# Second batch's rotary heads in another bank, no wait between the batches' products

### What does this kernel compute?

```python
def _L2_xattn_ref(query, key, value, mask, Wq, Wk, Wv, Wo):
    q = apply_rope((query @ Wq).reshape(b, t, h, d))
    k = apply_rope((key @ Wk).reshape(b, t, kv_h, d))
    v = (value @ Wv).reshape(b, t, kv_h, d)
    q = q.reshape(b, t, kv_h, g, d)
    logits = jnp.einsum('btkgd,bTkd->bkgtT', q, k).astype(jnp.float32) * ATTN_MULT
    logits = MAX_ATTN_VAL * jnp.tanh(logits / MAX_ATTN_VAL)
    logits = jnp.where(mask[:, :, None, :, :], logits, -1e+30)
    weights = jax.nn.softmax(logits, axis=-1)
    attn = jnp.einsum('bkgtT,bTkd->btkgd', weights, v)
    return attn.reshape(b, t, h * d) @ Wo
...
x = x + _L2_xattn_ref(_layernorm(x), ctx_4096, ctx_4096, mask, Wq, Wk, Wv, Wo)
```

### What does the change do?

The product of the second batch is written to columns 256 to 511 of `pT_ps`, the bank of the turned probabilities, whose columns 0 to 255 alone the rotary layer uses. Each batch has a semaphore of its own in place of the wait between them, and VectorE copies the two batches one after the other. TensorE turns the next probabilities only after the copies of the group before, and ScalarE's copy of them waits for both batches' heads. The other attention layer is as before.

```diff
+    heads_ps = [o_ps, pT_ps if rotary else o_ps]
...
-        s_th, s_mk, s_rot, s_o0 = S("tanh"), S("masked"), S("q_products"), S("heads_first_batch")
+        s_th, s_mk, s_rot, s_ob = S("tanh"), S("masked"), S("q_products"), [S(f"heads_{b}") for b in range(BATCHES)]
...
         def turn_p(g):                     # ScalarE
             cols = 4 * KEYS
             act.wait_ge(s_pt, base + g + 1)
-            if g:
-                act.wait_ge(s_o, base + g)
+            if g and rotary:
+                for b in range(BATCHES):
+                    act.wait_ge(s_ob[b], g)
+            elif g:
+                act.wait_ge(s_o, g)
             act.activation(pT[:, 0:cols], pT_ps[:, 0:cols], ACT.Copy).then_inc(s_pT, 1)
...
         def heads(g):                      # VectorE
-            ve.wait_ge(s_o, base + g + 1)
             if g:
                 ve.wait_ge(s_wo, base + g)
-            src = o_ps[:, :].rearrange("p (b h r) -> p b h r", b=BATCHES, h=HG)
-            ve.tensor_copy(o[:, :, :, :].rearrange("p h b r -> p b h r"), src).then_inc(s_oc, 1)
+            if rotary:
+
+                for b in range(BATCHES):
+                    ve.wait_ge(s_ob[b], g + 1)
+                    last = ve.tensor_copy(o[:, :, b, :], heads_ps[b][:, b * 256:(b + 1) * 256].rearrange("p (h r) -> p h r", h=HG))
+            else:
+                ve.wait_ge(s_o, base + g + 1)
+                src = o_ps[:, :].rearrange("p (b h r) -> p b h r", b=BATCHES, h=HG)
+                last = ve.tensor_copy(o[:, :, :, :].rearrange("p h b r -> p b h r"), src)
+            last.then_inc(s_oc, 1)
             beside.vector_heads(ve, g)
...
             if g:                          # TensorE, turn_p
                 pe.wait_ge(s_pT, base + g)
+                if rotary:
+                    pe.wait_ge(s_oc, base + g)
...
             for b in range(BATCHES):       # TensorE, heads
                 r = slice(b * C, (b + 1) * C)
                 lhs, rhs = (v[r, g % 2, 0, :], pT[r, 0:256]) if rotary else (values[:, g, b, :], pT[:, b * 256:(b + 1) * 256])
-                if rotary and b:
-
-                    pe.wait_ge(s_o0, g + 1)
-                last = pe.matmul(o_ps[:, b * 256:(b + 1) * 256], lhs, rhs, start=True, stop=True)
-                if rotary and b == 0:
-                    last.then_inc(s_o0, 1)
-            last.then_inc(s_o, 1)
+                last = pe.matmul(heads_ps[b][:, b * 256:(b + 1) * 256], lhs, rhs, start=True, stop=True)
+                if rotary:
+                    last.then_inc(s_ob[b], 1)
+            if not rotary:
+                last.then_inc(s_o, 1)
```

### What did one profiled run look like?

One profiled execution on the slowest core, in us unless ns is written; L12 is line 12 of the kernel. 1 busy time (PEld: TensorE's weight loads), 2 busy tenths in 40 slices (PEclk: granted clock), 3 DMA queues, 4 the chain that ended last, 5 costly groups with the idle time before them and its releaser, 6 DMA issues.

```text
span 398.0 us, 4749 instructions; the slowest of 8 cores (389.9 to 398.0 us)
## 1 busy us (share of the span) xinstructions
PE 329.3 (83%) x1535; PEld 212.8 (53%) x1535; DVE 215.8 (54%) x635; ACT 124.9 (31%) x339; POOL 97.8 (25%) x118
## 2 busy tenths in 40 slices
PE   0698798758599999997689899999998799349994
PEld 0598556345356656554345455565554566238771
DVE  6747571233865565653473244354335688465774
ACT  3454212024234323332011212122123466206552
POOL 2241215010221001110002332221124198003452
PEclk9999689869699999999999899999999899857997
DMA  7999997983358799998457889999995663000000
GB/s 191 224 295 337 330 271 142 223 218 113 53 124 244 159 260 284 287 239 226 134 142 224 216 229 259 318 272 282 295 306 164 224 177 110 0 0 2 2 2 26
DMA packets 26067, 75.64 MB, mean 190 GB/s; under 512 B 3326, under 2 KB 4122, under 8 KB 26036
## 3 DMA queue, kind: packets, MB, share of 16 engines
q1 hardware_dynamic: 17712, 56.39, 45.7%
q0 software_dynamic: 6080, 15.29, 20.6%
q10 hardware_dynamic: 2244, 3.59, 3.3%
HBM read 78.61 MB, written 0.32 MB: 198 GB/s over the span
## 4 chain that ended last, share of the span: by engine, by line
PE 67%; DVE 15%; ACT 6%; issue 5%; POOL 3%; ACTq 2%; DMA 1%; DVEq 0%
PE bank L1161 14%; PE bank L1272 14%; PE bank L1189 6%; PE bank L1261 4%; PE bank L1233 4%; PE bank L718 3%; PE bank L912 2%; ACTq L1711 2%; PE bank L1202 2%; DVE sb_f_gate L1796 2%; ACT sb_qT L1771 2%; PE bank L1247 2%; PE bank L748 1%; PE bank L706 1%; PE bank L54 1%
## 5 line engine op out<-in xcount | busy, mean ns | idle before, releaser
L1161 PE MATMUL bank<-sb_weights,sb_x_normed_turned 128*128 128x512 f32 x128 | 64.4, 635 | 0.7 <-ACT sb_x_normed_turned L318 0.7
L1272 PE MATMUL bank<-sb_weights,sb_heads 128*128 128x512 f32 x128 | 57.7, 594 | 0.8 <-DVE sb_heads L1147 0.8
L945 POOL TENSOR_TENSOR sb_probs<-sb_probs,sb_a_rtotal 128x256 f32<-128x256 f32 (+1 forms) x16 | 10.7, 670 | 143.2 <-DVE sb_a_rtotal L1138 143.2
L1272 PEld LDWEIGHTS bank<-sb_weights,sb_heads 128*128 128x128 f32 x128 | 23.1, 190 | 24.1 <-issue 22.9
L1161 PEld LDWEIGHTS bank<-sb_weights,sb_x_normed_turned 128*128 128x128 f32 x128 | 23.8, 202 | 20.8 <-issue 19.6
L1013 ACT ACTIVATE sb_qT<-bank 128x512 f32<-128x512 f32 x16 | 9.6, 597 | 71.6 <-PE bank L1202 71.6
L1147 DVE COPY sb_heads<-bank 128x512 f32<-128x512 f32 x16 | 11.1, 691 | 32.8 <-PE bank L1261 32.8
L232 POOL TENSOR_TENSOR sb_weights_low<-sb_weights,sb_weights_high 128x384 fp32r<-128x384 f32 (+2 forms) x18 | 23.3, 1317 | 15.7 <-ACT sb_weights_high L224 15.5
L1822 PEld LDWEIGHTS bank<-sb_f_x_part,sb_wide_weights 128*128 128x128 bf16 x336 | 22.3, 106 | 7.4 <-issue 3.6
L1822 PE MATMUL bank<-sb_f_x_part,sb_wide_weights 128*128 128x128 bf16 x336 | 23.4, 234 | 0.7 <-ACT sb_f_x_part L1760 0.7
L232 DVE TENSOR_TENSOR sb_weights_low<-sb_weights,sb_weights_high 128x640 fp32r<-128x640 f32 (+2 forms) x18 | 20.0, 1134 | 4.5 <-ACT sb_weights_high L224 4.0
(11 more groups left out here) (269 smaller groups left out, 633.7 us busy)
## 6 DMA issues: line engine op xcount, KB each, us to landing
sb_weights<-in_a_w SPq DMA_DIRECT2D x72, 512.0 KB, 9.6
sb_wide_weights<-in_a_w SPq DMA_DIRECT2D x8, 512.0 KB, 12.8
sb_wide_weights<-in_f_down POOLq DMA_DIRECT2D x7, 512.0 KB, 11.1
sb_wide_weights<-f_minus_down_zeros POOLq DMA_DIRECT2D x7, 512.0 KB, 12.8
sb_wide_weights<-in_f_gate_up POOLq DMA_DIRECT2D x7, 512.0 KB, 9.8
sb_wide_weights<-f_minus_gate_up_zeros POOLq DMA_DIRECT2D x7, 512.0 KB, 10.8
sb_weights<-in_f_down SPq DMA_DIRECT2D x5, 512.0 KB, 6.1
sb_weights<-in_f_gate SPq DMA_DIRECT2D x4, 512.0 KB, 5.5
```

The costliest lines, as they stand in the source:

```text
L1161: last = pe.matmul(q_ps[g][:, :], m.xT[:, k, :], w[:, i * D:(i + 1) * D], start=(k == 0), stop=(k == KT - 1))
L1272: last = pe.matmul(y_ps[:, :], o[:, h, :, :].rearrange("p b r -> p (b r)"), w[:, c], start=(g == 0 and h == 0), stop=(g == G - 1 and h == ...
```

### What were the times without the change?

| | |
|---|---|
| time, median of 3 | 399.95 us (399.46 to 400.95) |
| the profiled execution | 399.99 us; span of its slowest core 398.0 us |
| span of the cores | 389.9 to 398.0 us |
| granted clock of the cores | 0.930 to 0.947 |
| busy over the span | PE 83%, PEld 53%, DVE 54%, ACT 31%, POOL 25% |
| chain that ended last | PE 67%, DVE 15%, ACT 6%, issue 5% |
| of it, heads L1261 | 4% (both attention layers) |

### What was predicted before the run?

The prediction took TensorE to bound the rotary layer; 3.7 to 4.1 us from the ended waits plus a small part of up to 1.7 us from overlap made 399.95 - 4.2 = 395.8 us, between 393.5 and 398.2.

### Faster or slower?

New time over old: 0.9904, so faster.

| | before | changed |
|---|---|---|
| ratio to before | 1 | 0.9904 (0.9878 to 0.9931) |
| mean span of a core | 394.6 us (74 cores) | 391.6 us (179 cores) |

0.9904 x 399.95 us is 396.1 us, 3.85 us less, against 395.8 us forecast. The mean spans pool the executions of each kernel on several chips.

A forecast was written before the change was run, and what follows sets the result against it.

The forecast's parts named there:

- TensorE sets the pace: Rotary layer, 222 to 303 us: the chain of waits is almost only products, TensorE busy 11.74 of every 11.80 us.
- all eight pairs lie on the path: Rotary layer's products for the heads: all eight pairs count in the kernel's time, so at least 3.7 to 4.1 us go.
- the pair without the wait is four streams of 0.216 us: Products for the heads: 1.38 us per group should become about 0.87 us without the wait, 0.51 less.
- the two products may overlap: Second batch's first stream under the first batch's second: another 0.2 us per pair, up to 1.7 us, only a small part counted.
- the sum: Total saving forecast for the rotary layer's eight pairs: 4.2 us, from the ended wait and a small part of the overlap.
- the added copies are off the path: VectorE's two copies instead of one (0.69 us before) are covered by the next group's products, adding nothing.
- The strongest way to the other side: Rotary layer: DMA engines, already busy at 306 GB/s, make TensorE wait for weights, giving 399.3 us; chance 0.15 for within 0.5%.

### Why was the prediction right in its time, and wrong in its terms?

The kernel became 0.96% faster (0.9878 to 0.9931 of before), because TensorE, which sets the pace of the rotary layer, no longer waits between the two batches' products of the heads, and because without the wait the two products run at the same time. With that wait alone put back into the changed kernel, the pair took 1.38 us again, a group 11.78 us, and the layer's eight groups 80.7 us, as before the change; with the change the pair takes 0.63 us, a group 11.04 us and the eight groups 75.5 to 78.2 us.

- That TensorE sets the pace, and that all eight pairs lie on the path: right. 11.79 - 11.04 = 0.75 us is just what the pair lost, 1.38 - 0.63.
- That the pair without the wait is four streams of 0.216 us, as in products of 128 rows, and so the wait costs 0.51 us: right only for such products. With both products over all 128 partitions and no wait, the pair took 0.86 us, four streams one after the other. But the products here have 64 rows. In the trace before, the starts of the pair's streams and of the step behind it lie 0.32, 0.43, 0.32 and 0.31 us apart, together the 1.38 us, and only the 0.43 is over the wait. A kernel with 64 rows, no wait and no overlap was not run; by these rows it would take an estimated 1.26 us, so that the wait alone would be worth 0.12 us of a pair.
- That the two products may overlap, counted as next to nothing: this term was mis-sized. The products use different halves of the array's rows, and now different banks. Their first streams start within 0.01 us of each other and so do their second ones, 0.32 us later, and the pair fell to 0.63 us in every group. The saving in a group was 0.75 us and not the 0.53 us of the sum (4.2 / 8); over the layer it is 6.0 us and not 4.2. The Trainium skill ("TensorE: Matmul & The Clock Gate", Part 3: Packing small matmuls) says that products whose rows lie in different row groups run at the same time; the trace agrees, as the starts show.
- The gain is large because the kernel before was slow there, not because half the rows are a good shape. Two products of 128 rows in a row, filled up with zeros, gave a group of 11.12 us, only 0.08 us longer. The pair itself is 0.23 us longer so (0.86 us), but the step behind it, which loads weights over all rows, takes 0.44 us instead of 0.59, since behind products of 128 rows its weights start to load 0.22 us before they are needed, and behind products of 64 rows not before. That step took 0.59 us before the change too, so against the old kernel all of the 0.75 us counts.
- That the added copies are off the path: right for seven groups. In the last one they are not. From the start of the last pair to the layer's residual sum every core took 6.01 us before, and four of six cores took 5.65 us after (the others 5.35 and 6.12): VectorE's two copies (0.76 us) and then its three splits of the next layer's weights (4.17 us) now release the sum on most cores, where TensorE's last projection did before. So about half of the last pair's 0.75 us is lost there.
- The strongest way to the other side, transfers that no longer keep up: it happened in part. TensorE waited up to 1.5 us on a core for weights and up to 1.6 us for GpSimd's sum of the queries, which stood behind a wait for a transfer; in the kernel before such waits were 0.4 and 0.3 us, on one core each. Without the seven accumulating transfers that run beside, these waits were gone and the eight groups took 74.7 us on every undisturbed core, where they take 76.8 us on average with them. The kernel before lost only 0.2 us in this way, so about 1.9 us of the gain were given back. The sum held nothing for it.

So the forecast of 4.2 us came out at 3.85 us because errors nearly cancel, which is luck: 1.8 us too little for the pairs, against 1.9 us given back to waits and 0.4 us in the last group that were not in the sum. These measured terms add up to 6.0 - 1.9 - 0.4 = 3.7 us.

What stays open: the given back time is bound to the seven transfers, but not split between late weights and GpSimd's order, in which issuing them is work too. With GpSimd's wait moved one group later, the wait for the sum vanished and waits for weights of 0.9 and 1.6 us stood on the two cores that could be read.

### What carries over to other kernels?

A wait between two short products on the engine that sets the pace can cost more than its idle time in the profile (0.46 us a time here): where the two use different rows and banks, the second runs beside the first once the wait is gone, and the pair gained 0.75 us. Price such products by streams of the same number of rows (0.32 us here, and not the 0.216 us of full rows), and look at the step behind them, too: filling them up to all rows was almost as fast. Before such a gain is added up, look at what must keep up with the shorter step: where the transfer engines are already busy all the time, run both kernels without the side traffic, and compare the stage on cores with the same clock; the difference shows what will be given back. The last repetition of a step needs its own look, as what follows it may release the next stage.

### What did the runs show of the hardware?

- Two float32 products with 64 rows of contraction and 256 columns, on different halves of the rows and into different banks, take 0.63 us together, where one alone, with the wait behind it, takes 0.64 us: the second was free.
- Streams of 256 columns start 0.216 us apart in float32 products of 128 rows, and 0.32 us apart within one of 64 rows.
- Turning four blocks of 128x128 took 0.59 us behind products of 64 rows and 0.44 us behind products of 128 rows. The trace shows when the turn's first weights start to load: 0.22 us before their product, under the stream in front, behind 128 rows (242.18 against 242.40 us), and together with it behind 64 rows (252.12 us both). The Trainium skill ("TensorE: Matmul & The Clock Gate", Part 3: Packing small matmuls) says that a weight load runs under a product in flight only when their row groups differ. The trace does not agree with that sentence: behind 128 rows the load uses the same rows as the stream that it runs under. The same section lets a load for the background weight buffer be pulled ahead as well, which would fit, though no trace here shows that buffer. Why the load isn't pulled ahead behind 64 rows, no run here isolated.
- With 7 transfers of accumulating kind left out, the median landing of a 512 KB piece fell from 12.0 to 14.9 us on the undisturbed cores of the changed kernel to 4.8 to 5.4 us, while the products of a group took the same 11.04 us.
- In the kernel before, three of the eight cores had one group of the layer at a mean granted clock of 0.84 to 0.87, and it took 1.7 us more there; the other five had 1.00 in every group.
